# The last merged tile in two column halves, another split of the first rounding, and fewer unread products

**Trace summary.** How to read it: one execution, slowest core, us unless ns; L and a number is a source line. 1 busy time by engine, 2 the same in 40 slices (tenths; PEclk the granted TensorE clock), 3 DMA queues, 4 the chain that set the end, 5 groups by cost and what they waited for, 6 DMA issues and landing times. The chain is left out here.

```text
span 541.4 us, 7345 instructions
## 1 busy us (share of the span) xinstructions
PE 526.0 (97%) x2450; PEld 344.7 (64%) x2450; DVE 438.0 (81%) x808; ACT 300.2 (55%) x449; POOL 149.7 (28%) x101
## 2 busy tenths in 40 slices
PE   7889999999999999999999999999999999999996
PEld 6767788888888888888888444444444444344442
DVE  5687998979889799797678687778878777699984
ACT  4675674756557566575423645554554543976610
POOL 3369256745466455564231000000000000000000
PEclk9999999999999999999999999999999999999999
DMA  8925559695685966952467529578301102779774
GB/s 269 267 88 136 153 180 173 180 240 175 176 147 176 234 170 173 166 175 78 99 89 179 217 62 329 215 179 268 107 10 39 39 0 71 298 290 401 258 254 157
DMA packets 77600, 93.61 MB, mean 173 GB/s; under 512 B 36096, under 2 KB 54528, under 8 KB 75008
## 3 DMA queue, kind: packets, MB, share of 16 engines
q1 hardware_dynamic: 77568, 93.21, 62.4%
HBM read 59.77 MB, written 25.43 MB: 157 GB/s over the span
## 5 line engine op out<-in xcount | busy, mean ns | idle before, releaser
L1302 PE MATMUL gu<-hid,gu_T 128*128 128x512 f16 x504 | 112.9, 379 | 0.0
L1302 PEld LDWEIGHTS gu<-hid,gu_T 128*128 128x128 f16 x504 | 49.3, 98 | 59.5
L1119 ACT ACTIVATE hid<-gu,gu_mul 128x512 f32<-128x512 f32 x64 | 43.9, 686 | 56.1 <-PE gu L1302 48.1
L1211 DVE SCALAR_TENSOR_TENSOR hid<-gu,gu_mul,hid 128x512 f32 (+1 forms) x64 | 47.8, 748 | 30.0 <-PE gu L1302 18.2
L858 PE MATMUL mm<-wm_hi,p_hi 128*128 128x512 f32 x128 | 52.7, 412 | 1.8 <-DVE wm_lo L566 1.8
L1219 DVE TENSOR_REDUCE hmax<-hid 128x1 f32 (+2 forms) x48 | 53.2, 1120 | 0.7 <-DVE hid L1211 0.7
L858 PE MATMUL mm<-g_hi,c_hi 128*128 128x512 f32 x128 | 49.9, 390 | 1.7 <-issue 1.7
L858 PE MATMUL mm<-cT_hi,qT_hi 128*128 128x512 f32 x128 | 50.6, 395 | 0.7 <-DVE cT_lo L560 0.7
L1149 ACT ACTIVATE h<-hid,inv 128x1024 int8<-128x1024 f32 (+3 forms) x31 | 43.5, 1480 | 13.4 <-DVE gu_T L1248 13.4
L448 ACT ACTIVATE probs<-probs,nmax 128x512 f32<-128x512 f32 x32 | 23.1, 721 | 49.8 <-DVE nmax L617 49.7
L860 PE MATMUL mm<-wm_hi,p_lo 128*128 128x512 f32 x128 | 50.2, 393 | 0.0
(11 more groups left out here) (151 smaller groups left out, 1021.9 us busy)
## 6 DMA issues: line engine op xcount, KB each, us to landing
h_dram<-hid SPq DMA_DIRECT2D x3, 2816.0 KB, 9.3
hid<-h_dram SPq DMA_DIRECT2D x3, 2816.0 KB, 12.4
cb<-in_ctx_dram SPq DMA_DIRECT2D x28, 256.0 KB, 7.9
cx<-in_ctx_dram SPq DMA_DIRECT2D x7, 1024.0 KB, 10.4
x<-in_x_dram SPq DMA_DIRECT2D x5, 1024.0 KB, 6.2
x_dram<-x SPq DMA_DIRECT2D x20, 256.0 KB, 2.5
xq<-x_dram SPq DMA_DIRECT2D x5, 1024.0 KB, 10.5
x<-x_dram SPq DMA_DIRECT2D x5, 1024.0 KB, 4.9
```

The source lines that it names most:

```text
L1119: nc.scalar.activation(silu[SILU_AT[i]], gu[2 * (i % 3)][:], ACT.Silu, scale=gu_mul[:, 0, i:i + 1]).then_inc(silu_done, 1)
L1211: nc.vector.scalar_tensor_tensor(hid[:, b % SLOTS, i * L:(i + 1) * L], gu[2 * (i % 3) + 1][:], gu_mul[:, 1, i:i + 1], silu[SILU_AT[i]], AL ...
L1302: last = nc.tensor.matmul(gu[2 * (i % 3) + g][:], gu_T[:, g, h, i * P:(i + 1) * P], xT[p][:, h, :], start=h == 0, stop=h == T - 1)
```

**Old kernel.**

- time, median of 3 runs: 540.55 us (540.52 to 540.85)
- profiled execution: 543.3 us, its span 541.4 us
- TensorE busy: 526.0 us, 97% of the span
- VectorE busy: 438.0 us, 81%
- ScalarE busy: 300.2 us, 55%
- GpSimd busy: 149.7 us, 28%
- granted TensorE clock: 1.00 over the span

**Computes.**

```python
x = x + xattn(ctx, ctx, layernorm(x), mask, W_merge, b_merge)
    # scores -> softmax -> atted; swapaxes; atted^T @ W_merge^T + b
z = layernorm(x)
scale = sigmoid(clip_x) * max(abs(z)) / 127          # over all batches
zq = clip(round(z / scale), -128, 127) * scale
h = fake_quant(silu(zq @ Wg^T) * (zq @ Wu^T), clip_down)
x = x + h @ Wd^T
```

**Change tried.** The last merged tile of the last batch is computed in two halves of 256 columns. The first goes into its own bank and the second into the bank of the first tile, which is free by then; each half has all twelve products, with the same weights loaded again. VectorE adds the residual and takes statistics of each half when it is there, the second half's largest value starting from the first's, and then joins the statistics. Four unread products run in place of seven, into another bank, and wait for the add of the second tile, not the first. In the feed-forward block ScalarE rounds tiles 1, 2 and 3 of the first batch, where it had 1 and 2, and VectorE rounds tile 0 alone, where it had 0 and 3.

```diff
+                    def last_half(h):
+                        m, k, cols = B - 1, T - 1, HALVES[h]
+                        row = xs[m % 3][:, k, cols]
+                        dve.wait_ge(o_done, T * m + k + 1 + h)
+                        if h == 0:
+                            dve.wait_ge(resid_ready, T * m + k + 1)
+                            nc.vector.tensor_tensor_reduce(
+                                out=row, in0=mm[k][:, 0:D // 2], in1=row, scale=1.0, scalar=LOWEST,
+                                op0=ALU.add, op1=ALU.max, accum_out=max_half[:]).then_inc(half_made, 1)
+                            dve.wait_ge(half_made, 1)
+                        else:
+                            nc.vector.tensor_tensor_reduce(
+                                out=row, in0=mm[0][:, 0:D // 2], in1=row, scale=1.0, scalar=max_half[:],
+                                op0=ALU.add, op1=ALU.max,
+                                accum_out=ln2[:, m, 2 * T + k:2 * T + k + 1]).then_inc(x1_made, 1)
+                            dve.wait_ge(x1_made, T * B)
+                        nc.vector.bn_stats(st3[:, h, :], row).then_inc(stat2, 1)
+
-                    for k in range(T):
+                    for k in range(T - 1):
                         add_residual(B - 1, k)
                         row_stats2(B - 1, k)
-                        if k < T - 1:
-                            row_min2(B - 1, k)
-                            aggregate2(B - 1, k)
-                            if k == T - 2:
-                                last_variances(0)
-                    aggregate2(B - 1, T - 1)
+                        row_min2(B - 1, k)
+                        aggregate2(B - 1, k)
+                    last_variances(0)
+                    last_half(0)
+                    last_half(1)
+                    dve.wait_ge(stat2, T * B + 1)
+                    nc.vector.bn_aggr(ln2[:, B - 1, 2 * T - 2:2 * T], st3[:]).then_inc(row2_made, 1)
                     last_variances(1)
                     row_min2(B - 1, T - 1)
...
-                    for k in range(T):
+                    for k in range(T - 1):
                         merged(B - 1, k)
+                    for h, bank in enumerate((mm[T - 1], mm[0])):
+                        if h:
+                            pe.wait_ge(x1_made, T * (B - 1) + 1)
+                        for t in range(T):
+                            rows, moving = slice((T - 1) * P, T * P), HALVES[h]
+                            out_half = bank[:, 0:D // 2]
+                            nc.tensor.matmul(out_half, c_hi[:, t, rows], g_hi[:, t, moving], start=t == 0, stop=False)
+                            nc.tensor.matmul(out_half, c_hi[:, t, rows], g_lo[:, t, moving], start=False, stop=False)
+                            last = nc.tensor.matmul(out_half, c_lo[:, t, rows], g_hi[:, t, moving], start=False,
+                                                    stop=t == T - 1)
+                        last.then_inc(o_done, 1)
...
-                    pe.wait_ge(x1_made, T * (B - 1) + 1)
-                    for _ in range(7):
-                        nc.tensor.matmul(mm[0][:], c_hi[:, 0, 0:P], g_hi[:, 0, :], start=True, stop=True)
+                    pe.wait_ge(x1_made, T * (B - 1) + 2)
+                    for _ in range(4):
+                        nc.tensor.matmul(mm[1][:], c_hi[:, 0, 0:P], g_hi[:, 0, :], start=True, stop=True)
...
-                    for h in (1, 2):
-                        nc.scalar.activation(y8[:, h, :], zt[h][:], ACT.Copy, scale=inv[:, 0:1]).then_inc(affine, 2)
+                    for h in range(1, T):
+                        nc.scalar.activation(y8[:, h, :], zt[h][:], ACT.Copy,
+                                             scale=inv[:, 0:1]).then_inc(affine, 1 + h // (T - 1))
...
-                    own_round(0)
+                    dve.wait_ge(inverted, 1)
+                    nc.vector.tensor_scalar(y8[:, 0, :], zt[0][:], inv[:, 0:1], None, ALU.mult).then_inc(own_affine, 1)
                     first_ints(0, own_affine, 1)
-                    first_ints(1, affine, 2)
-                    own_round(3)
-                    first_ints(2, affine, 4)
-                    first_ints(3, own_affine, 2)
+                    first_ints(1, affine, 1)
+                    first_ints(2, affine, 2)
+                    first_ints(3, affine, 4)
```

More of the change, by code:

```diff
@@ L136, in attention @@
                 far_low = sb("far_low", [P, T], F32)
+                st3 = sb("st3", [P, 2, 6], F32)
+                max_half = sb("max_half", [P, 1], F32)
                 expc = sb("expc", [P, 2], F32)
@@ L167, in attention @@
                 warmed, far_half = sem("warmed"), sem("far_half")
-                z_add_made, z_made = sem("z_add_made"), sem("z_made")
+                z_add_made, z_made, half_made = sem("z_add_made"), sem("z_made"), sem("half_made")
                 block = ctx.enter_context(nc.Block())
@@ L197, in attention @@
                 LAST_ROWS = ((0, T - 1), (T - 1, T))
+                HALVES = (slice(0, D // 2), slice(D // 2, D))
                 def merge_bank(k):
@@ L1174, in _ @@
                     scale_of(0, gu[1][:, 0:1])
-                    def own_round(h):
-                        dve.wait_ge(inverted, 1)
-                        nc.vector.tensor_scalar(y8[:, h, :], zt[h][:], inv[:, 0:1], None, ALU.mult).then_inc(own_affine, 1)
                     def first_ints(h, signal, count):
```

**After the run.** Run time stayed within half a per cent, down by 0.31%.

The changed kernel takes 538.91 us (median of 20 runs, 538.31 to 541.09), the kernel before 540.54 us (20 runs, 539.78 to 544.16): a ratio of 0.9969, interval 0.9959 to 0.9979, so 1.7 us less (1.1 to 2.2). It is faster, and by more than was forecast.

A forecast was written before the change was run, and what follows sets the result against it. The prediction took the kernel as bound by TensorE, with the change acting only at the hand-over. Hand-over (-0.2 to +0.4 us) and rounding (0.4 us gained) summed to -0.6 to 0 us, likeliest about -0.3: 540.3 us, range 539.5 to 541.2.

The forecast's parts named there:

- The unread products held the hand-over: From attention to feed-forward, seven unread products run until 299.08 us, VectorE is done at 298.57; they end the stage, about 0.5 us later.
- The halves give VectorE nothing: Last merged tile: VectorE gets its first 256 columns about 0.4 us earlier, in idle time, and pays fixed instruction parts twice.
- The halves cost TensorE 0.5 to 1.1 us: Last merged tile: 24 half products at 0.13 to 0.16 us make it 3.2 to 3.8 us, for 2.7.
- The rounding is worth 0.4 us and may stall the batch behind: Feed-forward rounding: VectorE's 0.74 us on the fourth tile goes, worth 0.4 us on TensorE's path unless the batch behind stalls.
- the 0.7 us that three products fewer take away: At the hand-over, three unread products fewer take 0.7 us off TensorE.
- -0.2 to +0.4 us at the hand-over: Attention to feed-forward: the net move from fewer unread products and the time TensorE gives back to the halves.

**Why the prediction was too small.**

The kernel became 1.7 us faster (ratio 0.9969, interval 0.9959 to 0.9979). Three terms make it up in the traces, 1.4 us in sum, counted from the start of the last merged tile to the end of the span (248.6 us before, 247.2 us after): the hand-over gives 0.54 us, the rounding 0.47 us, and a pause in VectorE's program 0.38 us.

- **The unread products held the hand-over: right.** The prediction put the end of attention on the seven unread products, 0.5 us behind VectorE. With four products as the only edit, the stretch from the last merged tile to the second block (the feed-forward part) fell from 6.55 to 6.06 us.
- **The halves give VectorE nothing: nearly right.** VectorE was done 5.62 us behind the start of the tile with the halves and 5.74 us without. Of these 0.12 us the change keeps 0.05 (6.01 us for the stretch, and 6.06 us with the halves taken out), because its four unread products then end last, 0.10 us behind VectorE. This is read from traces: the changed kernel without its halves took 0.9991 of the time before (0.9974 to 1.0009), too wide to confirm it.
- **The halves cost TensorE 0.5 to 1.1 us: wrong, and this is the term that was mis-sized.** The prediction read the 188 ns of a weight load as time that a half product hides only in part, and gave it 0.13 to 0.16 us. The 24 half products came every 0.12 us (289.23 to 291.98 us, 23 steps), 2.88 us for the tile where it had been 12 steps of 0.227 us, 2.72 us. So the halves cost 0.16 us, and with the halves as the only edit the stretch took 6.71 us for 6.55. Each load's record still has 192 ns, and the next load starts 0.12 us behind it. A row of the kernel before could have told it: its 16 transposes, each with a weight load recorded at 141 ns, came every 0.10 us (295.56 to 297.22 us). The Trainium skill, "TensorE: Matmul & The Clock Gate", section "Back-to-back issue gap", gives 262 cycles for an isolated product of 256 columns and 518 for one of 512, which are estimates of 0.109 and 0.216 us at 2.4 GHz, and about 131 ns for 512 columns in a stream of loads and products. The traces, at a granted clock of 1.00, have 0.120 and 0.227 us, near the first two and not the third.
- **The rounding is worth 0.4 us and may stall the batch behind: right in size, and no stall came.** With the rounding as the only edit, the stretch from the second block to ScalarE's first activation of the gate fell from 5.18 to 4.71 us, and the 0.47 us stayed to the end.
- **What the prediction did not have: the pause.** In the last batch VectorE starts its last reduction 0.54 us behind the instruction ahead of it, on the path to the quantisation scale; in the changed kernel it is 0.16 us. Two empty waits put into VectorE's program of the kernel before, with no other edit, did the same. It was 0.54 us in all three kernels whose VectorE program was as before, and 0.16 us in all five where it had another length. So 0.38 us came because the change moved instructions, not because of the work that it moved. What the pause is was not shown. The Trainium skill, "Runtime: NRT & Kernel Launch", section "Instruction fetch mechanics", says that an engine's instruction memory is refilled in blocks of 256 instructions and that a crossing is mostly hidden; a crossing that isn't hidden would fit, and no run here shows one.
- **The sum.** The prediction added -0.2 to +0.4 us at the hand-over and -0.4 us in the rounding. With the halves at the measured 0.16 us against the 0.7 us that three products fewer take away, its own terms give 0.94 us less, 539.6 us, just inside its range; the pause takes it to 539.2 us. The measured median is 0.3 us under that, and 1.4 us lies inside the interval of 1.1 to 2.2 us. So two things took the time out of the range: the half products, priced too high, and the pause, which no term of the sum stood for.

The two profiles taken alone mislead: their spans differ by 5.0 us, of which 3.6 us lie ahead of the last merged tile, in stages that the change doesn't touch. Some 1.9 us of them are there after 16 us: TensorE's transposes of the merge weight start at 15.43 us before and at 13.55 us after, and only the profile before shows TensorE waiting 0.63 us for the context and 0.90 us for the merge weight to arrive. Another 1.4 us come from the meeting of a tiny VectorE instruction with GpSimd's additions near 47 us, which took 5.0 us in the profile before and 1.3 us in the one after: from ScalarE's instruction ahead of it to the next merged product it is 7.50 and 6.10 us. With the other rounding as the only edit, so with the same attention part as before, the last merged tile started 2.9 us earlier than in the profile before. Holding GpSimd back until the tiny instruction was done made the kernel before 1.1 us faster (ratio 0.9979, 0.9961 to 0.9997) and left everything from the last merged tile on as it was. That the change itself alters this meeting was not shown, and whether a part of the 0.3 us that the three terms leave comes from it stays open.

**What to carry to other kernels.**

A weight load's recorded time is not the step between two products: look for the step from one load to the next. Where there is no row at the new size, let the range reach down to half of the whole product's step, which is near what came here (0.120 for 0.227 us). When two profiles are compared, start both at the first instruction that the change touches, since earlier stages can differ by more than the change is worth. And where a gain shows in a place that the change did not touch, try it by shifting the program with empty instructions before you put it down to the change's work.

**What the runs showed of the hardware.**

- A weight load is recorded with 192 ns while the next one starts 0.12 us later: the records of consecutive loads overlap, as here at the last tile (the group of eight, shapes apart: busy us, mean ns | idle before).

```profile
L956 PEld LDWEIGHTS mm<-g_hi,c_hi 128*128 128x128 f32 x8 | 1.5, 192 | 0.0
```

  So did those of the 16 transposes in the kernel before: 141 ns recorded, a transpose every 0.10 us (duration ns, min/median/max, first and last start).

```profile
L930 PEld LDWEIGHTS zt<-ident,xq x16: 138/141/143, 295.3 to 297.1; 128*128 128x128 f32 x16
```

  A transpose of 128 columns came every 0.10 us and a product of 256 columns every 0.12 us, each with its own load, so these runs don't tell whether the columns or the load set the step of the half products.

- A VectorE instruction on two elements a row took 0.17 us with GpSimd held idle, and 1.3 or 5.0 us beside GpSimd's four additions of 1.3 us each: about the time of one of them, or of all four. The Trainium skill, "Advanced Engine Details and Errata", section "VectorE Performance Modes", says that VectorE's second port to the on-chip memory is shared with GpSimd, so that GpSimd's instructions and VectorE's two-port ones block each other. The wait agrees, 5.0 us beside GpSimd and 0.17 us apart; that this instruction used that port no run shows.
- A pause of 0.38 us in VectorE's program came and went with two empty instructions some 150 us ahead of it.
